# A gated cross-attention and feed-forward kernel on eight cores: key/value tiles further ahead of their product, two weight pieces queued earlier, weight checks moved

### What does this kernel compute?

```python
def _L0_xattn_ref(q, k, v, mask, kernel_q, kernel_k, kernel_v, bias_q, bias_k, bias_v):
    qp = jax.nn.relu(jnp.einsum('bsd,de->bse', q, Wq) + bias_q)
    kp = jax.nn.relu(jnp.einsum('bsd,de->bse', k, Wk) + bias_k)
    vp = jax.nn.relu(jnp.einsum('bsd,de->bse', v, Wv) + bias_v)
    scores = jax.nn.relu(jnp.einsum('bqe,bke->bqk', qp, kp))
    logits = scores / jnp.sqrt(dk) + mask
    out = jax.nn.relu(jnp.einsum('bqk,bke->bqe', logits, vp))
    return out

x = x + jnp.tanh(g_xattn[0]) * _L0_xattn_ref(_layernorm(x), ctx_1024, ctx_1024, mask, ...)
# gate, up: 512 -> 1536, down: 1536 -> 512, int32 weights times 1/127
x = x + jnp.tanh(g_ffn[0]) * _L0_ffn_ref(_layernorm(x), w_gate, w_up, w_down)
```

### What was edited?

On TensorE the key/value pairs run one more tile ahead of `meet`: pairs 4 and 5 come before `meet(0)`, and three more `meet`s stand after pair 7. VectorE's `keys_values` is split: the copy out of PSUM with the bias (`stage`), and the low part (`kv_lo_part`), and the mask checks, layer-norm statistics and down-weight check stand between the two or behind them. GpSimd issues the two gate/up pieces that need only the first context half before the three down loads instead of behind them. ScalarE makes four weight checks between the first queries and four behind `z_part(1, ...)`, none between the second queries (before: two, four and two), and VectorE's `largest(1)` moves ahead from behind `query(1, 2)` to right behind `query(1, 0)`.

```diff
+            def load_gate_up(n):
+                src, dst = gate_up_piece(n)
+                pool.dma_start(dst, src).then_inc(gate_up_loaded[n], 16)
+
+            pool.wait_ge(group_ready, ready_count(("v", TILES - 1)))
+            pool.wait_ge(x_loaded[KT - 1], 16)
+            for n in gate_up_order[:len(EARLY)]:
+                load_gate_up(n)
             for n in DOWN_ORDER:
...
-            pool.wait_ge(x_loaded[KT - 1], 16)
-            for n in gate_up_order:
-
-                pool.wait_ge(group_ready, ready_count(("v", TILES - 1) if n in EARLY else ("v", KT - 1)))
-                src, dst = gate_up_piece(n)
-                pool.dma_start(dst, src).then_inc(gate_up_loaded[n], 16)
+            pool.wait_ge(group_ready, ready_count(("v", KT - 1)))
+            for n in gate_up_order[len(EARLY):]:
+                load_gate_up(n)
...
             for e in range(DC):
                 query(0, e)
-                if e < 2:
-                    check_weights(e)
+                check_weights(e)
...
-                for i in range(2, 6):
+                for i in range(DC, 2 * DC):
                     check_weights(i)
...
                 for e in range(1, DC):
                     query(1, e)
-                    if e < 3:
-                        check_weights(5 + e)
...
-            for i in range(len(kv_pairs)):
-                keys_values(i)
-                if i == 3:
-                    check_mask(0)
-                    norm_scale(0)
-                if i == 4:
-                    check_mask(1)
-                    for j in range(TILES):
-                        normalise(0, j)
-                if i == 5:
-                    check_mask(2)
-                    norm_scale(1)
-                if i == 6:
-                    check_mask(3)
-                    dve.wait_ge(mask_checked, MASK_LOADS)
-                    dve.wait_ge(flags_cleared, 1)
-                    largest(0, mask_max)
-                    check_down(1)
+            for i in range(4):
+                stage(i)
+                kv_lo_part(i)
+            stage(4)
+            check_mask(0)
+            norm_scale(0)
+            kv_lo_part(4)
+            stage(5)
+            check_mask(1)
+            for j in range(TILES):
+                normalise(0, j)
+            kv_lo_part(5)
+            stage(6)
+            check_mask(2)
+            norm_scale(1)
+            check_mask(3)
+            stage(7)
+            kv_lo_part(6)
+            dve.wait_ge(mask_checked, MASK_LOADS)
+            dve.wait_ge(flags_cleared, 1)
+            largest(0, mask_max)
+            check_down(1)
+            kv_lo_part(7)
             check_down(2)
...
                 query(1, 0)
-                query(1, 1)
-                for j in range(TILES):
-                    normalise(2, j)
-                query(1, 2)
                 dve.wait_ge(down_squared, 1)
                 dve.wait_ge(weight_checked, 2 * DC)
                 largest(1, weight_max)
+                query(1, 1)
+                for j in range(TILES):
+                    normalise(2, j)
+                query(1, 2)
                 query(1, 3)
...
-            for t in range(TILES, KT):
+            keys_values(TILES)
+            for t in range(TILES + 1, KT):
                 keys_values(t)
-                meet(t - TILES)
+                meet(t - TILES - 1)
+            meet(KT - TILES - 1)
             meet(KT - 4)
```

More of the change, by code:

```diff
@@ L481, in first, with stage @@
                 nc.vector.tensor_tensor(lo, src, hi.bitcast(f32), ALU.subtract).then_inc(first_split, 1)
-            def keys_values(i):
+            def stage(i):
                 for name in kv_pairs[i]:
@@ L490, in keys_values, with kv_lo_part @@
                         .then_inc(staged_kv, 1)
+            def kv_lo_part(i):
                 for name in kv_pairs[i]:
@@ L620, in attention @@
                 query(1, 0)
+                dve.wait_ge(down_squared, 1)
+                dve.wait_ge(weight_checked, 2 * DC)
+                largest(1, weight_max)
                 query(1, 1)
@@ L624, in attention @@
                 query(1, 2)
-                dve.wait_ge(down_squared, 1)
-                dve.wait_ge(weight_checked, 2 * DC)
-                largest(1, weight_max)
                 query(1, 3)
```

### Where does the old version spend its time?

The page is one execution under the profiler, slowest core; times in us unless marked ns, Lnnn a source line. Parts: engine busy times, 40 slices in busy tenths (PEclk is TensorE's granted clock), DMA queues, the critical chain, the costliest instruction groups (busy, mean ns, idle before and its releaser), DMA issues.

```text
span 271.5 us, 2889 instructions; the slowest of 8 cores (264.7 to 271.5 us)
## 1 busy us (share of the span) xinstructions
PE 255.8 (94%) x1124; PEld 209.8 (77%) x1124; DVE 132.0 (49%) x211; ACT 95.4 (35%) x155; POOL 14.4 (5%) x21
## 2 busy tenths in 40 slices
PE   1999999999999599959999999999999999999995
PEld 0788888888887488848888888888888888888883
DVE  1655999999672421852436542232326232223234
ACT  3663424122267129591454422222121212121220
POOL 0117000117000000000000000000000000000000
PEclk9999999999999689998999999999999999999999
DMA  6999934553999100000000000000002100000004
GB/s 156 321 364 343 326 125 156 157 152 97 276 309 367 48 0 0 0 2 0 2 5 2 1 0 4 0 0 0 0 2 103 51 0 2 0 0 0 2 0 155
DMA packets 8198, 23.95 MB, mean 88 GB/s; under 512 B 736, under 2 KB 992, under 8 KB 8176
## 3 DMA queue, kind: packets, MB, share of 16 engines
q1 hardware_dynamic: 5264, 13.63, 15.2%
q0 software_dynamic: 2912, 10.03, 12.4%
HBM read 21.56 MB, written 2.10 MB: 87 GB/s over the span
## 4 chain that ended last, share of the span: by engine, by line
PE 88%; ACT 5%; DVE 3%; DMA 2%; issue 2%; DVEq 0%; ACTq 0%
PE bank L856 32%; PE acc L869 8%; PE acc L870 8%; PE acc L706 5%; PE acc L707 5%; PE acc L708 5%; PE bank L708 4%; PE bank L706 4%; PE bank L707 4%; ACT bias_kv L397 3%; PE bank L754 3%; DMA rows<-first_in_dram 2%; PE bank L799 2%; PE bank L802 2%; PE bank L803 2%
## 5 line engine op out<-in xcount | busy, mean ns | idle before, releaser
L672 DVE TENSOR_TENSOR staged<-bank,staged 128x512 f32<-128x512 f32 x24 | 16.6, 692 | 63.7 <-PE bank L856 61.4
L856 PE MATMUL bank<-turned,gate_up 128*128 128x512 f32 x192 | 45.4, 390 | 0.0
L856 PE MATMUL bank<-shared,gate_up 128*128 128x512 f32 x192 | 45.1, 389 | 0.0
L856 PEld LDWEIGHTS bank<-turned,gate_up 128*128 128x128 f32 x192 | 36.0, 188 | 7.9 <-issue 0.4
L856 PEld LDWEIGHTS bank<-shared,gate_up 128*128 128x128 f32 x192 | 36.0, 188 | 7.5
L869 PE MATMUL acc<-ffn_down,value_hidden 128*128 128x512 f32 x96 | 37.8, 393 | 0.0
L870 PE MATMUL acc<-ffn_down,value_hidden 128*128 128x512 f32 x96 | 37.4, 390 | 0.0
L462 ACT ACTIVATE value_hidden<-staged 128x512 fp32r<-128x512 f32 x24 | 15.2, 633 | 46.9 <-DVE staged L672 46.9
L457 ACT ACTIVATE staged<-bank 128x512 f32<-128x512 f32 x24 | 14.4, 599 | 41.4 <-PE bank L856 41.3
L674 DVE TENSOR_TENSOR value_hidden<-staged,value_hidden 128x512 fp32r<-128x512 f32 x24 | 16.6, 692 | 19.5 <-ACT value_hidden L462 19.5
L869 PEld LDWEIGHTS acc<-ffn_down,value_hidden 128*128 128x128 f32 x96 | 18.0, 188 | 3.7
(11 more groups left out here) (90 smaller groups left out, 379.6 us busy)
## 6 DMA issues: line engine op xcount, KB each, us to landing
mask_rows<-mask_t_dram SPq DMA_DIRECT2D x4, 1024.0 KB, 9.7
ffn_down<-wd_t_dram POOLq DMA_DIRECT2D x3, 1024.0 KB, 6.7
gate_up<-wu_t_dram POOLq DMA_DIRECT2D x4, 768.0 KB, 17.1
gate_up<-wg_t_dram POOLq DMA_DIRECT2D x4, 768.0 KB, 17.3
rows<-first_in_dram SPq DMA_DIRECT2D x4, 512.0 KB, 8.1
rows<-second_in_dram SPq DMA_DIRECT2D x4, 512.0 KB, 7.6
rows<-x_dram SPq DMA_DIRECT2D x8, 256.0 KB, 11.9
out_dram<-rows SPq DMA_DIRECT2D x7, 256.0 KB, 2.1
```

The lines of the kernel that those rows point to most:

```text
L672: nc.vector.tensor_tensor(s, bank[place["u", b, c] % BANKS][:, :], s, ALU.mult).then_inc(hid_full, 1)
L856: last = mm(dst[:, :], left, right, start=(i == 0 and not large), stop=(i == len(terms) - 1))
```

### How fast was the old version?

| what | value |
|---|---|
| time, 3 runs | 273.2 us median (272.76 to 273.54) |
| the profiled execution's own time | 273.29 us |
| its span, slowest core (3) | 271.5 us |
| spans of cores 0 to 7 | 270.3, 267.5, 269.2, 271.5, 265.3, 268.5, 264.7, 268.7 us |
| mean granted TensorE clock, cores 0 to 7 | 0.986, 0.992, 0.987, 0.981, 0.994, 0.993, 0.993, 0.987 |
| busy: TensorE, VectorE, ScalarE | 255.8 (94%), 132.0 (49%), 95.4 us (35%) |
| 24 matmuls of key/value pair 4 on core 3 | first starts at 31.14, the `meet` behind them at 36.61 us |
| 12 matmuls of `meet(0)` | 36.61 to 39.42 us, where the next pair starts |
| GpSimd issues the third down load, then eight gate/up pieces | from 62.66 to 67.6 us |

### Did it help?

The kernel now needs 3.0% less time.

The changed kernel took 264.46 us (median of 5 runs, 263.83 to 281.56), the kernel before 273.04 us (5 runs, 270.76 to 273.54). The ratio is 0.970, interval 0.966 to 0.974: 8.2 us, or 3.0%, off; the medians lie 8.6 us apart.

The account below looks back on a forecast made before the run. The prediction took TensorE to bound the kernel: 3.0 + 1.65 + 1.8 + 3.4 - 1.5 = 8.3 us off on core 3, about 7 us on the slowest core, giving 266.0 us, range 263.3 to 269.8.

Parts of the forecast that it names:

- The wait for the weight flag: TensorE on core 3: with all checks ahead of the second queries, the 3.0 us wait and 1.65 us of low clock vanish.
- The gap at the branch on the mask flag: TensorE's 3.5 us before the first attend, read as instructions fetched behind weights; a shorter last queue takes 1.8 us off.
- The low clock behind that gap: TensorE on core 3, after the gap before the first attend: most of the low clock goes, 11 x 0.31 = 3.4 us.
- The longer lead of keys and values: VectorE's low part of pair 4 waits for the first product: 2.5 us more idle, about 1.5 us new TensorE wait.
- The last step: Other cores lost less clock, so the slowest core gains somewhat less than 8.3 us, about 7 us: 266.0 us.
- the sum of 8.3 us: Total gain on core 3: 3.0 + 1.65 + 1.8 + 3.4 - 1.5 = 8.3 us.
- The slow way that it named: Delayed mask flag stalls TensorE 4 us, the clock falls, the branch still costs 3.5 us: 274.5 us; slower had chance 0.03.

### Why was the prediction right, and where its sizes were off?

The prediction of 266.0 us, range 263.3 to 269.8, held: 264.46 us. The main cause of the gain is that two idle stretches of TensorE closed, 6.1 us of the 9.0 us between comparable slow cores, and that the low clock behind them went away, 4.5 us more; about 1.7 us were given back before them. The moved weight checks closed one stretch (3.0 us, and 1.7 us of low clock), the earlier end of the weight traffic the other (3.1 and 2.8 us). The keys and values running further ahead cost time. Point by point:

- The wait for the weight flag. It said that with all gate/up checks made ahead of the second queries, the 3.0 us wait would vanish and 1.65 us of low clock with it. Measured 3.0 and 1.7 us; with the checks moved alone the wait was gone on all cores and the kernel took 269.67 us against 274.15 us.
- The gap at the branch on the mask flag. It read the 3.5 us as instructions fetched behind the weight traffic, which a shorter queue at that time would avoid. The mechanism was right. With 1.5 MB of traffic put back behind the changed queue, the gap returned, up to 3.2 us, and the kernel took 273.39 us; with the branch taken out of the kernel before, and the traffic left, there was no gap on any core, and it took 267.69 us against 271.07 us. The traces show the fetch itself: on every core of the kernel before, a 16 KB packet of instructions ended 1.58 to 1.65 us before TensorE restarted, and none came when the branch was out. On the slow core it started 0.9 us behind the last matmul ahead of the branch, in the changed kernel 2.3 us ahead of it. The Trainium skill states under "Runtime: NRT & Kernel Launch", section "Instruction fetch mechanics", that a taken branch whose target lies outside the pages held "forces a DMA fetch of the target page before execution can continue". The traces agree: the gap goes with the branch, and on the slow cores it lasts until 2 to 3 us behind the end of the traffic (traffic to 89 us, restart at 91.22; to 93.5 us with the traffic put back, restart at 96.33).
- Its size was off. The prediction took 1.8 us off the gap, from a core whose traffic ended earlier and whose gap was 1.7 us, as if that were the price of the branch itself. It was no floor: on that core the traffic delayed the fetch too, which started 1.1 us ahead of the last matmul instead of 2.3. In the changed kernel, where the traffic ended 3 to 5 us ahead, the gap was 0.2 to 0.7 us. So the term was 3.1 us on the slow core, not 1.8.
- The low clock behind that gap. It took 3.4 us, from a window of 11 us at a mean clock of 0.69; the instructions there became 2.8 us shorter. TensorE was idle for the first 1.0 us of the low clock (90.21 to 91.22 us), which costs nothing.
- The longer lead of keys and values. It expected VectorE to idle 2.5 us more and TensorE to wait 1.5 us for the mask flag, with nothing to win on a slow core. VectorE idled 1.55 and 1.30 us, TensorE waited 0.9 us. On one chip the changed kernel took 264.60 us and the same without the lead 263.53 us: this part of the change is a loss of about 1.1 us. The sign was right. VectorE's idle time, 2.85 us in all, was put a little too small and TensorE's wait 0.6 us too large.
- The last step took the sum of 8.3 us down to about 7, since other cores had lost less clock. This was the wrong turn: the slowest core sets the time, it had lost the most clock, and the comparable slow cores gained 9.0 us. The mean of the eight cores' spans fell by 7.2 us, the slowest by 8.9, and the median time by 8.6 us.

That the sum came so close to the 9.0 us is partly luck: the gap was put 1.3 us too small and the low clock behind it 0.6 us too large, the cost of the lead 0.6 us too large, and 0.7 us of the 1.7 us given back has nothing to do with the change (0.6 us of low clock at the start, 0.1 us of a later start). The slow way that it named, 274.5 us, is not added up: 273.2 + 4.0 - 4.65 gives 272.6 us, and the low clock behind the stall would have to make the other 1.9.

Each part alone ran only on a chip where TensorE had a lower clock and came to the branch later. There the checks alone took 4.5 us off, the queue alone 2.8 us (5.8 were expected of the gap and the clock behind it), and both without the longer lead 8.3 us; the intervals of these ratios are too wide to tell 8.3 from the sum, 7.3. How far each part goes alone at full clock was not measured.

### What carries over to other kernels?

A branch in an engine's program can be a transfer: look at what the DMA engines do when the engine gets there, and let large loads end some microseconds ahead, or issue them behind it (the second was not tried). An idle stretch of about 3 us can cost TensorE more than its length, since matmuls behind it run at the lower clock. It is not sure to: behind the flag's 3.0 us the clock fell to its lower level on seven of eight cores of the kernel before, and on three of eight with the queue alone changed. Price both, the second by the instructions that lie in the slow stretch. Running one stage further ahead also holds its buffers longer: here the key slots were freed one pair later, and VectorE, which had no idle time behind that to catch up, passed it on to the next flag.

### What did the runs show of the hardware that was not expected?

The granted clock has more than the two levels that the first traces show. On one of the chips all cores ran stretches of many microseconds at 0.81, with TensorE busy, as here on core 4 of the kernel with only the checks and the queue changed (windows of two and four microseconds; the clock stands third from the end, before the DMA share and GB/s):

```profile
12.00:14.00 2.00, 2.00 (x11) 1.63 (x10) 1.83 (x3) 0.96 (x2) 0.00 (x0) 1.00 1.07 197
...
16.00:18.00 2.00, 2.00 (x9) 1.70 (x8) 0.67 (x2) 0.00 (x0) 0.00 (x0) 0.81 0.98 226
18.00:20.00 2.00, 2.00 (x10) 1.65 (x9) 0.69 (x1) 0.63 (x1) 0.00 (x0) 0.81 0.98 391
20.00:24.00 4.00, 4.00 (x17) 3.34 (x16) 2.13 (x3) 3.24 (x6) 2.70 (x2) 0.81 1.03 348
```

It fell there with no idle time ahead of it, so it is not the drop behind a wait that this case turns on. The Trainium skill describes such a third state, 13/16 of the full clock for a whole die, under "TensorE: Matmul & The Clock Gate", Part 1. The level agrees with it, but two things differ. In this trace the stretches came by pairs of cores: cores 6 and 7 had 0.81 from 85 to 100 us, while cores 4 and 5 of the same die stayed at 1.00 from 54 us on. And elsewhere the same work ran on all eight cores at 1.00 (means of 0.997 to 1.000), so the load alone doesn't set it. What does was not found.
